# Moving the 32-byte offsets of the wide weight slots behind the large SBUF tiles of a two-layer graph kernel

**Trace summary.** One profiled execution on the slowest core, in us unless ns is written; L12 is line 12 of the kernel. 1 busy time (PEld: TensorE's weight loads), 2 busy tenths in 40 slices (PEclk: granted clock), 3 DMA queues, 4 the chain that ended last, 5 costly groups with the idle time before them and its releaser, 6 DMA issues.

```text
span 2300.9 us, 29470 instructions
## 1 busy us (share of the span) xinstructions
PE 2284.7 (99%) x11496; PEld 1909.5 (83%) x11496; DVE 2045.8 (89%) x1860; ACT 1247.2 (54%) x957; POOL 349.7 (15%) x292
## 2 busy tenths in 40 slices
PE   8999999999999999999999999999999999999999
PEld 6888988888888888888888888889788888888887
DVE  7898788788989999999999999998988888888888
ACT  4444444444454454454454454446766676666665
POOL 1111212122212222222222222221000000000000
PEclk9999999999999999999999999999999999999999
DMA  9888877877677766776776776768999999999997
GB/s 366 333 331 314 304 288 294 307 275 276 259 272 291 264 233 244 267 264 239 269 261 240 270 262 240 271 224 309 383 398 392 400 395 393 407 406 407 407 406 297
DMA packets 119082, 716.69 MB, mean 311 GB/s; under 512 B 13216, under 2 KB 14240, under 8 KB 39072
## 3 DMA queue, kind: packets, MB, share of 16 engines
q1 hardware_dynamic: 99792, 681.29, 77.9%
q10 hardware_dynamic: 19152, 33.53, 4.1%
HBM read 697.02 MB, written 17.74 MB: 311 GB/s over the span
## 4 chain that ended last, share of the span: by engine, by line
PE 94%; DVE 3%; DMA 1%; ACT 1%; issue 1%; ACTq 0%; SPq 0%; POOLq 0%; POOL 0%; DVEq 0%
PE s_ps L773 21%; PE s_ps L764 21%; PE s_ps L766 21%; PE part_ps L773 6%; PE part_ps L766 5%; PE part_ps L764 5%; PE nat L741 5%; PE nat_hi L741 5%; DVE a_lo L550 1%; DMA raw<-adj 1%; ACT a_hi L373 1%; PE nat L828 1%; DVE acc L579 0%; PE nat L794 0%; DMA feat_f<-items 0%
## 5 line engine op out<-in xcount | busy, mean ns | idle before, releaser
L373 ACT ACTIVATE a_hi<-raw 128x2048 fp32r<-128x2048 f32 (+1 forms) x589 | 1103.2, 1877 | 850.5 <-PE s_ps L766 366.4
L550 DVE TENSOR_TENSOR a_lo<-raw,a_hi 128x2048 fp32r<-128x2048 f32 (+2 forms) x589 | 1273.1, 2167 | 211.0 <-ACT a_hi L373 204.2
L764 PE MATMUL s_ps<-a_hi,feat 128*128 128x512 f32 (+1 forms) x2276 | 891.8, 393 | 4.1 <-ACT a_hi L373 3.9
L766 PE MATMUL s_ps<-a_hi,feat 128*128 128x512 f32 (+1 forms) x2276 | 880.5, 388 | 0.0
L773 PE MATMUL s_ps<-a_lo,feat 128*128 128x512 f32 (+1 forms) x2276 | 614.6, 390 | 5.2 <-DVE a_lo L550 4.4
L352 POOL TENSOR_TENSOR acc_plane<-acc_plane,raw 128x512 f32<-128x512 f32 (+1 forms) x276 | 348.5, 1263 | 1238.2 <-DVE a_lo L550 1237.8
L773 PEld LDWEIGHTS s_ps<-a_lo,feat 128*128 128x128 f32 x2276 | 419.4, 188 | 109.4 <-DVE a_lo L550 20.9
L764 PEld LDWEIGHTS s_ps<-a_hi,feat 128*128 128x128 f32 x2276 | 428.9, 188 | 96.2 <-issue 6.0
L579 DVE TENSOR_TENSOR acc<-acc,raw 128x1536 f32<-128x1536 f32 (+1 forms) x296 | 507.4, 1714 | 0.0
L766 PEld LDWEIGHTS s_ps<-a_hi,feat 128*128 128x128 f32 x2276 | 429.0, 188 | 89.3
L766 PE MATMUL part_ps<-a_hi,feat 128*128 128x512 f32 (+1 forms) x580 | 221.5, 384 | 0.0
(11 more groups left out here) (90 smaller groups left out, 767.2 us busy)
## 6 DMA issues: line engine op xcount, KB each, us to landing
raw<-adj SPq DMA_DIRECT2D x624, 1024.0 KB, 7.0
raw<-adj_last SPq DMA_DIRECT2D x30, 544.0 KB, 4.6
x_and_d<-x1d ACTq DMA_DIRECT2D x20, 258.0 KB, 5.2
x_in<-x_and_d ACTq DMA_DIRECT2D x20, 258.0 KB, 10.6
x_in<-xs ACTq DMA_DIRECT2D x20, 256.0 KB, 2.7
out<-res ACTq DMA_DIRECT2D x20, 256.0 KB, 8.1
feat_f<-items SPq DMA_DIRECT2D x19, 256.0 KB, 7.7
part_of_second<-res ACTq DMA_DIRECT2D x18, 256.0 KB, 3.3
```

The costliest lines, as they stand in the source:

```text
L373: nc.scalar.activation(a_hi[:, st.s % SPLIT, 0:st.width], raw[:, st.slot, 0:st.width], ACT.Copy).then_inc(a_hi_ready, 1)
L550: nc.vector.tensor_tensor(a_lo[:, st.s % SPLIT, 0:width], raw[:, st.slot, 0:width], a_hi[:, st.s % SPLIT, 0:width].bitcast(f32), ALU.subtr ...
L764: nc.tensor.matmul(out_, feat[lo][:, t], high[:, t * n:t * n + n], start=opens and t == 0, stop=False)
L766: last = nc.tensor.matmul(out_, feat[hi][:, t], high[:, t * n:t * n + n], start=False, stop=False)
```

**Timings so far.**

- device time, three runs: 2302.23 us median (2301.94 to 2303.78)
- profiled execution: own time, span: 2302.97 us, 2300.9 us
- TensorE matmul busy: 2284.7 us (99%), 11496 instructions
- VectorE busy: 2045.8 us (89%)
- ScalarE busy: 1247.2 us (54%)
- GpSimd busy: 349.7 us (15%)
- chain that ended last: PE 94%, DVE 3%, DMA 1%, ACT 1%
- HBM read and written: 697.02 MB, 17.74 MB
- granted TensorE clock, mean: 0.998

**Task.**

```python
h = relu(layernorm(x))                                     # 10000 x 128
x = x + relu(adj @ (item_feat @ W_item.T + b_item) + h @ W_user.T + b_user)
h = relu(layernorm(x))
d = where(isinf(adj.sum(1) ** -0.5), 0, adj.sum(1) ** -0.5)
x = x + ((d[:, None] * adj * d[None, :]) @ h) @ W.T + b    # adj is 10000 x 10000, fp32
```

**Change tried.** A feature slot takes 2048 bytes of each partition and a `weights` tile of 4 x 129 fp32 takes 2064 bytes, which the allocation rounds to 2080. Before, the seven wide slots lay among the others, so every tile behind an odd number of them began 32 bytes past a multiple of 64 (counted from the first slot): slots 12 to 24, 26, 28, 30 to 58 and `raw`, `a_hi`, `a_lo` and all that follows them. After, the 52 slots of 2048 bytes come first, then `raw`, `a_hi`, `a_lo` and the small tiles, then one area with the seven wide slots, 2080 bytes apart. No instruction, semaphore, buffer count or shape changes.

```diff
-    feat, feat_f32, weights = [], [], {}
-    for i in range(SLOTS):
-        at = (nc.sbuf_base + 31) // 32 * 32
-        wide = [k for k in TURNED if turned_slot[k] == i]
-        if wide:
-            weights[wide[0]] = sb(f"weights{wide[0]}", [128, C, F + 1])
-            feat.append(nc.alloc_sbuf_tensor_at(f"feat{i}", [128, C, F], f32r, offset=at))
-        else:
-            feat.append(sb(f"feat{i}", [128, C, F], f32r))
-        feat_f32.append(nc.alloc_sbuf_tensor_at(f"feat_f32_{i}", [128, C, F], f32, offset=at))
+    wide_slots = sorted(turned_slot.values())
+    narrow_at = (nc.sbuf_base + 31) // 32 * 32
+    narrow = [sb(f"narrow{i}", [128, C, F], f32r) for i in range(SLOTS - len(wide_slots))]
     raw = sb("raw", [128, RAW, C * R])
     a_hi = sb("a_hi", [128, SPLIT, C * R], f32r)
     a_lo = sb("a_lo", [128, SPLIT, C * R], f32r)
...
+    WIDE = C * F * 4 + 32
+    wide_at = (nc.sbuf_base + 31) // 32 * 32
+    wide_area = sb("wide_area", [128, len(wide_slots) * WIDE // 4])
+    feat, feat_f32, weights = [], [], {}
+    for i in range(SLOTS):
+        if i in wide_slots:
+            at = wide_at + wide_slots.index(i) * WIDE
+            k = next(k for k in TURNED if turned_slot[k] == i)
+            weights[k] = nc.alloc_sbuf_tensor_at(f"weights{k}", [128, C, F + 1], f32, offset=at)
+        else:
+            at = narrow_at + (i - sum(j < i for j in wide_slots)) * C * F * 4
+        feat.append(nc.alloc_sbuf_tensor_at(f"feat{i}", [128, C, F], f32r, offset=at))
+        feat_f32.append(nc.alloc_sbuf_tensor_at(f"feat_f32_{i}", [128, C, F], f32, offset=at))
```

**Estimate beforehand.** The prediction took TensorE to bound the kernel from end to end. From 2302 us it took 0 for instructions and 0 to 2 us of waits, giving 2301 us, range 2255 to 2309 us.

**Outcome.** New time over old: 0.9921, so faster.

The changed kernel takes 2284.39 us (median of four runs, 2284.03 to 2284.64) against 2302.09 us before: a ratio of 0.9921, 95% interval [0.9904, 0.9939], or 17.7 us less. The profiled execution took 2284.18 us with a span of 2282.1 us, 18.8 us under the span before.

What follows compares the result with a forecast made beforehand.

Steps and rivals of the forecast that it cites:

- the likeliest case: Whole kernel: time within 0.2% of the old 2302 us, chance 0.52, with 2301 us predicted.
- TensorE bounds the kernel from end to end: Whole span: 8568 matmuls, 0.23 to 0.24 us apart in the chain; faster copies, sums or transfers win only some 8 us.
- No effect of the stationary slots' offset: Weight loads of the stationary slots: moving these by 32 bytes was expected to gain nothing.
- The 19 ns a matmul: Streamed side: about 19 ns a matmul beyond 213 ns for 512 columns, held likelier to be a fixed cost.
- The test: Second pass: low slots of both offsets have weight loads of 186 to 192 ns, in one cluster, so nothing expected.
- The way to a gain: Streamed rows: a 32-byte offset costs one more line in 33; 60 us would go, near 2242 us; faster: chance 0.32.
- The way to slower: SBUF reads and writes: new places collide, each matmul spaced 2 ns wider, 17 us, 2319 us; slower: chance 0.16.

**Why the prediction was right about the range and missed the likeliest case.**

**Main cause.** A split matmul streams `a_hi` or `a_lo` against a stationary feature slot that is loaded just before. If the two tiles start at the same address modulo 256 bytes, matmuls settle at 226 to 227 ns from start to start; if not, they take some 231 to 234 ns (229 at a distance of 192 bytes). Before the change 3720 of 8150 such matmuls used slots that were off by 32 to 224 bytes; after it 488 do, and the mean spacing went from 230.6 to 228.1 ns. With all else untouched, moving `a_hi` and `a_lo` by 128 bytes took the changed kernel from 2284.4 to 2315.8 us, and moving everything together by 32 bytes left it at 2284.1 us. Writes into the two streamed tiles are no part of it: with these moved by 128 bytes, pairs that are off are spaced 232.5 ns during the writes and 232.6 ns without any. Multiples of 64 are not the reason: they only happen to bring the slots of 2048 bytes and the streamed tiles to one residue.

**TensorE bounds the kernel from end to end, so only the matmul spacing can bring a gain: right.** TensorE's waits rose from 8.3 to 11.1 us and the copies kept their durations, while the mean spacing fell from 230.6 to 228.1 ns; times 8150 matmuls that is 20 us, against 18.8 us of span. The engines beside TensorE contributed nothing.

**No effect of the stationary slots' offset, judged by their weight loads of 186 to 192 ns: this step failed.** A load's own duration is 188 to 189 ns in the mean in the kernels here, off or not. The cost shows in when the next matmul starts, and that was to be seen in the old trace: in one row block of the second pass the step of chunk 8, whose two slots agree with the streamed tiles, took 2.72 us and that of chunk 12, whose slots are 32 and 64 bytes off, took 2.79 us, with `a_hi` and `a_lo` in the same places. The test was right in kind (slots of both offsets in one stretch) and read off the wrong column, the duration of the load in place of the start of the matmul. The Trainium skill, "TensorE: Matmul & The Clock Gate", section "Step-by-step: what each phase is for", says that loading the next tile's weights does not take SBUF read bandwidth from the running matmul. The constant 188 ns would fit that. The spacing does not: with `a_hi` and `a_lo` alone moved by 128 bytes against the slots it went from 228.1 to 232.5 ns in the mean, so where the stationary tile lies against the streamed one does change the pace. The measurement decides.

**The 19 ns a matmul over the 213 ns that 512 columns take at 2.4 GHz are a fixed cost: half wrong.** 13 to 14 ns of them stay in the best stretches (226.7 ns). The other part, 0 to 7 ns, depends on the distance and gave the 17.7 us. The likeliest time, 2301 us, was too high by 16.6 us for this reason.

**The way to a gain that it named, one line more in 33 of each streamed row when a tile starts 32 bytes off, worth 60 us: the wrong mechanism.** With the streamed tiles and all slots of 2048 bytes 32 bytes off a multiple of 64 the kernel takes 2284.1 us, the same as with all of these aligned. The range reached down for a smaller share of that effect and so held the time by luck, for a reason that is not the real one.

**The way to slower, matmuls 2 ns further apart because the new places collide: the mechanism was nearly the true one, with the sign turned.** The places of the two operands do matter, in pairs, and the change made most pairs agree; that the loss in the others is a collision of reads is not shown. With 32 bytes put in front of `raw` in the changed kernel, and so in front of `a_hi` and `a_lo` too, all slots of 2048 bytes are off and it takes 2320.5 us. That this is close to the 2319 us forecast for this way is luck, as its 2 ns came from no row.

**What to carry to other kernels.**

When TensorE is busy all the time, lay out its stationary and its streamed tiles so that their start addresses agree modulo 256 bytes; here being off cost 31 to 36 us of 2284. One odd-sized tile (2080 bytes here) shifts all that is allocated behind it, so put odd sizes last, and check residues of pairs of operands, not alignment to a power of two alone. Look for such an effect in the distances between the starts of neighbouring matmuls, step by step, since the mean duration of a matmul shows it only as 3 ns in 393, and weight load durations and waits not at all.

**What the runs showed of the hardware.**

The spacing of 512-column fp32r matmuls with a weight load before each, nearly all at the granted 2.4 GHz (mean granted share 0.997 to 0.999 in the profiled executions), depends on the distance between the two operands modulo 256: 227.7 ns over the 7045 pairs that agree in the changed kernel, 232.5 ns at a distance of 128 bytes (`a_hi` and `a_lo` moved by 128) and 233.3 ns at one of 224 (moved by 32). A distance of 192 costs little: 228.9 ns, before and after the change (30 and 33 pairs). The size of the penalty is not one number for each distance: at 128 bytes pairs took 234.8 ns where only one slot in the kernel was so placed, and 232.5 ns where all slots of 2048 bytes were. With `a_hi` alone 128 bytes off and `a_lo` agreeing, the distance behind a matmul of the first product was 234.6 ns and behind one of the second 230.3, though both are off by 128. After a pair that is off, or a gap, three more matmuls are slower in the changed kernel (231.4, 230.5 and 230.9 ns) and then the spacing settles, at 226.9 ns in the mean from the seventeenth on. It is not so everywhere: with `a_hi` and `a_lo` moved together by 32 bytes, the one slot that still agrees runs at 226.7 ns straight behind pairs that are off.

What stays open: which of the weight load's or the stream's reads waits, and what sets the first three places. The changed kernel still has five wide slots off by 96 to 224 bytes, in 488 matmuls; moving them too was not tried.
